# First half of S: sixteen channels by 32 columns for its first eight groups, and loops that wait for four of them

**Profiler page.** How to read it: one execution, slowest core, us unless ns; L and a number is a source line. 1 busy time by engine, 2 the same in 40 slices (tenths; PEclk the granted TensorE clock), 3 DMA queues, 4 the chain that set the end, 5 groups by cost and what they waited for, 6 DMA issues and landing times. The chain is left out here.

```text
span 367.2 us, 7568 instructions; the slowest of 8 cores (360.0 to 367.2 us)
## 1 busy us (share of the span) xinstructions
PE 284.9 (78%) x2932; PEld 178.4 (49%) x2932; DVE 239.8 (65%) x790; ACT 177.9 (48%) x313; POOL 91.7 (25%) x94
## 2 busy tenths in 40 slices
PE   0568877846495689999999999787946788878992
PEld 0112421533242587987877878344415544444441
DVE  0088569948202770468895899795459675968991
ACT  1012401550203844887865645533556366876552
POOL 0000000004000206868778888800102000000000
PEclk9998968996878657999999999955865787989998
DMA  7997999999999932596977774660600069255777
GB/s 199 311 339 244 284 347 328 339 345 331 328 334 339 359 136 69 175 320 204 314 258 216 269 258 134 202 241 5 237 2 0 2 209 361 121 231 226 320 314 291
DMA packets 14232, 87.56 MB, mean 238 GB/s; under 512 B 1812, under 2 KB 2420, under 8 KB 6772
## 3 DMA queue, kind: packets, MB, share of 16 engines
q1 hardware_dynamic: 14196, 87.08, 68.9%
HBM read 68.20 MB, written 18.87 MB: 237 GB/s over the span
## 5 line engine op out<-in xcount | busy, mean ns | idle before, releaser
L1102 POOL TENSOR_TENSOR tiles<-tiles,act_out 128x512 f32<-128x512 f32 x64 | 80.4, 1273 | 29.6 <-ACT act_out L1068 29.0
L995 PE MATMUL Rp<-Wskip,xts 128*128 128x128 f32 x512 | 74.0, 291 | 3.7 <-PEq L599 2.8
L995 PEld LDWEIGHTS Rp<-Wskip,xts 128*128 128x128 f32 x512 | 70.8, 204 | 9.0 <-issue 3.3
L225 DVE BATCH_NORM_STATS2 bst<-tiles 128x6 f32<-128x64 f32 (+1 forms) x352 | 57.2, 241 | 7.9 <-POOL tiles L1102 7.9
L578 DVE TENSOR_TENSOR S<-Sp,Sh 99x512 f16<-99x512 f32 (+1 forms) x56 | 37.7, 673 | 33.6 <-ACT Sh L571 33.5
L225 DVE BATCH_NORM_STATS2 rows<-tiles 128x6 f32<-128x256 f32 x128 | 42.2, 412 | 26.6 <-DMA tiles<-in_x 26.6
L178 PE MATMUL Yp<-tiles,tab 128*64 128x512 f32 x128 | 37.0, 735 | 23.7 <-DMA Rt<-in_tab_r 13.3
L1068 ACT ACTIVATE act_out<-Rp,itau 128x512 f32<-128x512 f32 x64 | 43.6, 685 | 21.0 <-PE Rp L1007 19.9
L571 ACT ACTIVATE Sh<-Sp,tab 99x512 f16<-99x512 f32 (+1 forms) x56 | 38.2, 686 | 17.1 <-PE Sp L563 15.7
L591 DVE STREAM_TRANSPOSE tiles<-tiles 128x512 f32<-128x512 f32 x64 | 41.1, 680 | 0.0
L1224 PE MATMUL Rp<-tiles,Wskip 32*64 32x512 f32 x512 | 36.5, 683 | 0.8 <-DVE tiles L591 0.8
(11 more groups left out here) (162 smaller groups left out, 290.7 us busy)
## 6 DMA issues: line engine op xcount, KB each, us to landing
tiles<-in_x SPq DMA_DIRECT2D x11, 2048.0 KB, 18.9
xts<-in_xt SPq DMA_DIRECT2D x32, 512.0 KB, 5.3
out<-xts SPq DMA_DIRECT2D x11, 1024.0 KB, 5.0
tiles<-in_fw SPq DMA_DIRECT2D x4, 2048.0 KB, 19.1
more_weights_ahead<-in_fw SPq DMA_DIRECT2D x3, 2048.0 KB, 33.7
S<-in_conv SPq DMA_DIRECT2D x6, 1024.0 KB, 7.8
out<-rows SPq DMA_DIRECT2D x5, 1024.0 KB, 5.1
xts<-in_fw SPq DMA_DIRECT2D x1, 2048.0 KB, 16.0
```

Source lines behind the costliest of these rows:

```text
L225: return nc.vector.bn_stats(bst[:, st, g, :], tiles.rearrange("p t b (w c) -> p (t b w) c", c=C)[:, :, 2 * g:2 * g + 2])
L995: last = nc.tensor.matmul(Rp[ch % BR][:, P * i:P * i + P], xts[:, u % XT, P * wp:P * wp + P], Wskip[:, :], start=i == 0, stop=False)
L1102: nc.gpsimd.tensor_tensor(chunk(ch), chunk(ch), act_out[:, ch % AO, :], ALU.add).then_inc(x1_ready, 1)
```

**Starting point.**

| what | value |
|---|---|
| time, median of 2 runs | 374.45 us (373.19 to 375.71) |
| the profiled execution | 368.94 us, span 367.2 us on the slowest core |
| busy over the span: PE, DVE, ACT, GpSimd | 78%, 65%, 48%, 25% |
| 124 to 139 us (layer 0 ahead of its loop) | PE busy 13.37 of 15.00, granted clock 0.50 |
| 139 to 165 us (layer 0, start of its loop) | PE busy 25.65 of 26.00, granted clock 0.92 |
| 272 to 285 us (layer 1 ahead of its loop) | PE busy 5.98 of 13.00, granted clock 0.50 |
| 285 to 300 us (layer 1, start of its loop) | PE busy 12.25 of 15.00, granted clock 0.83 |

**Reference program.**

```python
# layer 0
x = x + L0(gn(x))
#   res = X @ W_res + b_res
#   X_ft = rfft2(X);  top = X_ft[:, :, :16, :16] . w0;  bot = X_ft[:, :, -16:, :16] . w1   (mode by mode, 64 x 64)
#   L0 = silu(irfft2(top and bot, zeros elsewhere) + res)
# layer 1
x = x + L1(gn(x))
#   out_trunc = einsum("bxyi,xyio->bxyo", fft of x [:16, :16], w)
#   L1 = irfftn(out_trunc, zeros elsewhere) + x @ skip_kernel + skip_bias
```

**Patch.** The first eight groups hold 16 channels by 32 columns, the next eight 8 channels by 64 columns, and the 16 of half 1 stay. Four groups are made ahead of the loop, in the steps -8, -6, -4 and -2, each from one batch of rows; the other 28 follow in the steps 0 to 27. Chunk 0 waits for four groups, chunk 8 for eight. A group of 16 channels has sixteen weight loads and sixteen matmuls of 32 columns.

```diff
-        S_OPS = [(0, w0, 64, o) for w0 in (0, 64) for o in range(0, C, 8)] + [(1, 0, 128, o) for o in range(0, C, 4)]
-        S_EARLY = 8
+        S_OPS = [(0, w0, 32, o) for w0 in (0, 32) for o in range(0, C, 16)] + [(0, 64, 64, o) for o in range(0, C, 8)]\
+            + [(1, 0, 128, o) for o in range(0, C, 4)]
+        S_EARLY, S_FIRST = 4, 8
...
-        S_AT = {t: n for n, t in enumerate([*range(-S_EARLY, 0), *(4 + 13 * i // 12 for i in range(24))])}
-        S_NEEDED = {0: S_EARLY, 16: 2 * S_EARLY, HC: len(S_OPS)}
+        S_AT = {t: n for n, t in enumerate([*range(-S_FIRST, 0, 2), *range(len(S_OPS) - S_EARLY)])}
+        S_NEEDED = {0: 4, 8: 8, 16: 16, HC: len(S_OPS)}
...
         def s_before(n):
-            return n - 3 if n < S_EARLY else max(n - 1, S_EARLY)
+            return 0 if n < S_EARLY else n - 1
...
-                STEPS = range(-S_EARLY, NCH + 13)
+                STEPS = range(-S_FIRST, NCH + 13)
...
-                STEPS = range(-S_EARLY, NCH + LAG)
+                STEPS = range(-S_FIRST, NCH + LAG)
```

More of the change, by code:

```diff
@@ L518, in program @@
         QG = C // 16
-        LOW_AT = {-S_EARLY: ((0, 0), (1, 0), (0, 1), (0, 2), (1, 1)), 2 - S_EARLY: ((0, 3), (1, 2)), 4 - S_EARLY: ((1, 3),)}
+        LOW_AT = {-S_FIRST: ((0, 0), (1, 0), (0, 1), (0, 2), (1, 1)), 2 - S_FIRST: ((0, 3), (1, 2)), 4 - S_FIRST: ((1, 3),)}
         def sixteen(rows, g):
```

**Forecast.** TensorE was taken to pay inside the loops and to bound layer 0's, busy 25.65 of 26 us. Layer 0 plus 3, layer 1 plus 4 less 0.7 gave about plus 6.3 us: likeliest 380.6 us, range 376.0 to 384.5.

**After the run.** Change in run time: +4.1%.

The kernel became slower: 386.65 us (median of 12 runs) against 372.69 us for the kernel before in the same job, a ratio of 1.041 with a 95% interval of 1.035 to 1.048: 14 us by the medians and 15 by the ratio. The forecast was 6.3 us. The profiled execution of the changed kernel has a span of 383.6 us on its slowest core.

What follows compares the result with a forecast made beforehand.

Steps and rivals of the forecast that it cites:

- the price of the four narrow groups in each loop: Inside both loops: 64 more matmuls per layer, adding 3.5 to 5 us in layer 0 and 4 to 5 in layer 1.
- about 1 us of waits that the groups would fill: Layer 0's loop: TensorE's waits for ACT, filled by the added matmuls, take about 1 us off the 3.5 to 5.
- The way to the other side: Both loops: extra matmuls fill only TensorE's waits and bring the full clock earlier; with the earlier starts, about 372 us.
- The groups behind them keep their pace: Layer 1's loop: the 24 groups after the four in its first steps run as fast as before, adding nothing.
- the gain ahead of the loops: Ahead of the loops: S ready sooner with four groups to wait for, gaining 0.7 us in layer 1, about 0.1 in layer 0.

**Why the prediction was wrong.**

**The main cause: the clock.** More than half of the 15 us is TensorE's clock, which the prediction took to rise as it had before. In layer 0's loop the 2.4 GHz came 15 to 18 us after the first chunk in place of 5 to 8, and in that time each step with one of the new narrow groups (sixteen matmuls of 32 columns) took 3.46 us, where the same step takes 1.85 at the full clock. What shows it is a kernel that differs from the changed one only in that the four narrow groups of the loop stream 64 columns per matmul in place of 32: more work, no load less, the clock up after 4 to 7 us, and layer 0's loop takes 98.7 us in place of 104.6 (96.6 before). When layer 1's groups were widened as well, the changed kernel came down from 4.1% to 0.85% above the kernel before. The same widening of layer 1's groups in the kernel before gains 0.9%, so about 2.3 of the 4.1% (1.041 over 1.0085, times 0.991) is what the lower clock cost, some 8.5 us.

**The step that failed** is the price of the four narrow groups in each loop: plus 3 us in layer 0 and plus 4 in layer 1, where the loops took 8.0 and 9.3 us more. It priced them at 0.9 to 1.0 us each at the full clock and at most 1.6 at the half clock, and left everything around them at the speed it had. It asked what sixteen narrow matmuls cost at a given clock, and not what becomes of the clock with them. In layer 0 all four ran at the half clock, 1.53 us each, and the half clock was paid by the skip product (1.91 us for 1.05) and the product with S (0.59 for 0.38) in the same steps as well. It also took off about 1 us of waits that the groups would fill, where TensorE was idle for only 0.35 us in the 26 us that it went by. The way to the other side that it named was wrong in sign: it had the extra matmuls bring the full clock earlier, and they brought it later.

**"The groups behind them keep their pace" failed in layer 1.** The clock dropped there again in the loop's first half, and a batch of 32 skip products took 3.72 us for 1.97; in all the loop stood at the half clock for 25.6 us in place of 11.7. In layer 1 this isn't due to the shape alone: in the kernel before, with its old groups merely moved from steps 4 to 28 to steps 0 to 23, layer 1's loop went from 72.8 to 78.0 us, with 23.6 at the half clock and no load added, while layer 0's stayed at 96.5.

**Right: the gain ahead of the loops.** 0.7 us in layer 1 and 0.1 in layer 0 were forecast; on the core looked at, layer 1 showed 0.6 (3.60 to 2.97 us from the last rows to the last S) and layer 0 nothing.

**What is left with the clock mended comes near the forecast, and that may be luck.** With the groups widened in both kernels, the changed one is 1.8% slower (1.0085 over 0.991), some 6.5 us, where 6.3 was forecast as the whole. By loops, layer 0 keeps 2.2 us (forecast 3) and layer 1 4.9 (forecast 4). No run takes the added weight loads away alone, so that this is their price, as the forecast had it, is not shown. In layer 1 the clock isn't fully mended either: the changed kernel's loop is still at the half clock for 9.4 us, against 6.4 in the widened kernel before.

**Between the loops** 1.6 us came back, more than the 0.6 gained ahead of layer 1's loop, which are part of it. The rest means little: the same stretch took 0.9 us less than in the kernel before in two kernels that left what stands ahead of layer 1's loop as it was. With the change in layer 0 alone the kernel was 2.2% slower, with layer 1's loop at 73.4 us (72.8 before): the layers lose independently.

What stays open is how layer 1's share of 4.9 us divides into loads, waits for S and the clock at its loop's start, and what in a narrow group holds the clock down.

**What to carry to other kernels.**

Where a change makes matmuls narrow, or puts them in a stretch that starts at the half clock, price the whole stretch at both levels of the clock and not the new matmuls alone: in layer 0 the lower clock cost 5.9 us, and everything else that the change did at most 2.2. When a loss is suspected to be the clock, let the same matmuls stream more columns that are then written over, and look at the granted clock beside the time: if the clock rises sooner and the kernel gets faster by doing more, it was the clock. Four groups to wait for in place of eight bought 0.6 us in layer 1, because the rows came in four batches and the last product follows the last batch either way.

**What the runs showed of the hardware.**

A full busy record said little about the clock here. In the changed kernel TensorE was recorded busy 4.00 of 4.00 us in three stretches on end, 138 to 150 us of core 1, with the clock at 0.50 throughout; with the same groups twice as wide, and the same busy record, it was at 1.00 from 146 us on. The Trainium skill, "TensorE: Matmul & The Clock Gate", in the section on the HAM clock gate, says that the throttled state is the default and that activity releases it. The traces agree as far as they begin every loop at 0.50 and rise later; the 12 us at 0.50 with the engine recorded busy throughout show that a full busy record did not go with the release.

A matmul of these groups was free to be twice as wide: sixteen, each behind a weight load of its own, took 1.53 us at 1.2 GHz with 32 columns and 1.53 with 64, and 0.89 us at 2.4 GHz with either. And streaming columns that nobody reads made even the tuned kernel before 0.9% faster (0.987 to 0.995), with 6.4 us of layer 1's loop at the half clock in place of 11.7: the clock no longer dropped in that loop's first half.
